# Three attention layers and a whitening layer on one core: the next input's first block normalised in one step, its halves split one step sooner

## The chip, the core and the metric

One core of a Trainium2 chip runs the whole program in one launch. Its engines each run their own list of instructions and meet at semaphores: TensorE (PE, matmuls; its weight loads stand apart as PEld), VectorE (DVE), ScalarE (ACT), GpSimd (POOL) and SyncE (SP), which here only starts DMA transfers. The metric is the device time of one execution in microseconds (us), less is better, as a median over runs.

## What is computed

The input is eight images of 256 channels and 1024 positions. Two multi-head attention layers follow each other, then a single-head one, then a whitening and colouring step. The change touches the two multi-head layers alone. One of them is, for each image:

```python
h = _group_norm(xf, gn_gamma, gn_beta)
qkv = jnp.einsum('oc,bcn->bon', w_qkv, h) + b_qkv[None, :, None]
sim = jnp.einsum('bhdi,bhdj->bhij', q, k) * scale
attn = jax.nn.softmax(sim, axis=-1)
out = jnp.einsum('bhij,bhdj->bhid', attn, v)
out = jnp.einsum('oc,bcn->bon', w_out, out) + b_out[None, :, None]
return out.reshape(b, c, height, width) + x
```

There are 8 heads of 32 channels, and `_group_norm` uses 32 groups of 8 channels. The normalised image `h` is what Q, K and V are projected from.

## The kernel before, in words

`multi_head_layers` goes through 16 units, one for each image and layer (`MHA_UNITS`); units 0 to 14 are a loop on every engine, and unit 15 is written out behind it. A unit treats two groups of four heads (`s` = 0, 1), and each group takes 16 steps. A step covers one quarter of the queries and two blocks of keys, and each engine has a fixed part in it:

- TensorE, in this order: one `burst` (line 694, four products whose maxima are wanted later), the scores of heads 0 and 1 (`scores`, line 704), then `attend` for the step two back (lines 716 and 721), the scores of heads 2 and 3, and at most one `item`: a projection that belongs to a neighbouring unit. Items are placed by the tables `ITEM_AT` and `OUT_AT`: V in steps 2 and 3, O (the output projection of the unit before, lines 678 to 680) in steps 5 to 8, Q in steps 9 and 10, K in steps 11 and 12.
- ScalarE, per step: four exponentials (line 511), one for each head's scores. Some steps add a copy of the attention sums (`take_avs`, line 529), a rounding (`high_part`, line 534) or a V copy (line 522).
- GpSimd, per step: `add_pair` (line 437), the sum of the two key blocks' probabilities, which `attend` needs two steps later. Some steps add `divide` (line 443) and `low_part` (line 449).
- VectorE, per step: the maximum of a burst (line 849), and what takes an item out of PSUM.

Scores and items share three PSUM banks in turn (`RING = 3`). TensorE may write the next one only when the one three places back has been read, by ScalarE for scores and V and by VectorE for the rest (`wait_bank`, line 623). So in step 5 the scores of head 3 wait for the exponential of head 0 of the same step, and item O waits for that of head 1.

While a unit runs, the normalised image of the next unit is prepared, in two blocks of 128 channels (k = 0, 1). For each block ScalarE makes two passes over 128x1024 elements: part 0 writes the half-precision image `h_part[0]` (line 546; the trace names this buffer `shared`), part 1 writes the full-precision `h_full` (line 548). GpSimd then subtracts the two (`split_h`, line 424) for `h_part[1]`, the low half. Item Q of step 9 is the first to read them:

```python
if kind == "Q" and i == 0 and s == 0:
    pe.wait_ge(h_split, u * CB + 2 * CB)
```

These are lines 806 and 807: TensorE waits there until both blocks are split. The order of all this is set by the tables `NORM_AT` (line 143), which says in which step ScalarE does which (block, part) behind its last exponential, and `SPLIT_AT` (line 144), which says in which step GpSimd does which block's subtraction, behind that step's `add_pair`, `divide` and `low_part`. No scheduler stands between these tables and the engines' lists: what they say is the order in which the instructions are issued.

Of the kernel before, what the change touches and what calls it, by code (L numbers as in the profile page):

```python
# [22 lines left out]
B = 8  # L23
# [116 lines left out]
STATS_STEPS = (2, 3)  # L140
STATS_ITEM = 6
BURST_STEP = 13
NORM_AT = {4: (0, 0), 5: (0, 1), 6: (1, 0), 7: (1, 1)}
SPLIT_AT = {6: 0, 8: 1}
CHAIN_FROM = 8
BIAS_STEP = 2

# [8 lines left out]
def is_last(u):  # L156

    return isinstance(u, int) and u == MHA_UNITS - 1


def item_at(s, step, last):

    if step in ITEM_AT:
        kind = ITEM_AT[step][0]
        if last and (kind in "QK" or s == 1):
            return None
        return ITEM_AT[step]
    if s == 0:
        return OUT_AT.get(step)
    return ("G", 0) if step == STATS_ITEM and not last else None  # L170
# [82 lines left out]
def multi_head_layers(nc, t, x_in, w_in, vec_in):  # L253

    X, vec, eps, gmat, ident = t["X"], t["vec"], t["eps"], t["gmat"], t["ident"]
    with ExitStack() as ctx:
# [81 lines left out]
        def ring_index(u, s, step, tile):  # L338

            return u * RING_UNIT + (len(FIRST_RING) + ring_place(s, step, tile, is_last(u)))  # L340

        def bank_of(s, step, tile, last):
            return ring_ps[:, (len(FIRST_RING) + ring_place(s, step, tile, last)) % RING, :]
# [15 lines left out]
        def step_count(u, s, step):  # L359

            return u * (NG * STEPS) + (s * STEPS + step + 6)

        def quarter_count(u, s, quarter):

            return u * (NG * QUARTERS) + (s * QUARTERS + quarter + 2)
# [55 lines left out]
        def _(pool):  # L421
            def split_h(n, k):
                pool.wait_ge(h_made, n * CB + (k + 1))
                nc.gpsimd.tensor_tensor(h_part[1][:, k, :], h_full[:, k, :], h_part[0][:, k, :], ALU.subtract).then_inc(h_split, 1)  # L424
# [51 lines left out]
            def unit(u):  # L476
                last = is_last(u)
                chain = None
                for s in range(NG):
                    for step in range(STEPS):  # L480
# [5 lines left out]
                        if last:  # L486
                            continue
                        if s == 0 and step in SPLIT_AT:
                            split_h(u + 1, SPLIT_AT[step])
                        if s == 1 and step == STATS_STEPS[-1]:  # L490
# [13 lines left out]
        @block.scalar  # L504
        def _(act):
            def exponentials(u, s, step, g):

                if g == 0:
                    act.wait_ge(step_done, step_count(u, s, step - 4))
                act.wait_ge(ring_full, ring_index(u, s, step, g) + 1)  # L510
                nc.scalar.activation(probs[step % 4][:, g, :], bank_of(s, step, g, is_last(u)), ACT.Exp,  # L511
                                     scale=HEAD_SCALE).then_inc(act_free, 1)

            def high(bank, count, out, bias, half):

                act.wait_ge(ring_full, count)
                nc.scalar.activation(out[:, half * HALF:(half + 1) * HALF], bank, ACT.Identity,
                                     bias=bias).then_inc(high_made, 1)

            def take_v(bank, count, s, half):  # L520
                act.wait_ge(ring_full, count)
                nc.scalar.copy(v_keys[s][:, half * JB // 2:(half + 1) * JB // 2, :],
                               bank.rearrange("p (j d) -> p j d", d=P)).then_inc(act_free, 1)

            def take_avs(steps, z, parity):

                act.wait_ge(step_done, steps)
                act.wait_ge(att_low, z)
                nc.scalar.copy(avs_sb[parity][:], avs_ps[:]).then_inc(avs_taken, 1)  # L529

            def high_part(z, parity, s, quarter):
                act.wait_ge(att_made, z + 1)
                at = slice(quarter * QUARTER, (quarter + 1) * QUARTER)
                nc.scalar.copy(att_part[0][:, s, at], avs_sb[parity][:, 0:QUARTER]).then_inc(att_high, 1)

            def norm_ready(n, k, part):

                act.wait_ge(gn["link"], (n + 1) * CHAIN_LINKS)
                if part == 1:
                    act.wait_ge(h_split, (n - 1) * CB + (k + 1))  # L540

            def norm(b, n, k, part):

                scale, bias = gn["small"][:, 4, k:k + 1], gn["small"][:, 5, k:k + 1]
                if part == 0:
                    nc.scalar.activation(h_part[0][:, k, :], X[:, b, k, :], ACT.Identity, scale=scale, bias=bias)
                    return
                nc.scalar.activation(h_full[:, k, :], X[:, b, k, :], ACT.Identity, scale=scale,
                                     bias=bias).then_inc(h_made, 1)

            nc.scalar.activation(credit[:, 4:5], gmat[:, 0:1], ACT.Exp).then_inc(act_free, ACT_CREDIT)
            act.wait_ge(x_loaded[0], 16)
            act.wait_ge(gn["link"], CHAIN_LINKS)
            for k in range(CB):
                for part in range(2):
                    norm(0, 0, k, part)
            act.wait_ge(vec_loaded, 16)
            act.wait_ge(zero_made, 6)
            bias = [[vec[:, 0, BQ, s:s + 1], vec[:, 0, BK, s:s + 1]] for s in range(NG)]
            for s in range(NG):  # L560
                first = 1 if s == 0 else 8
                if s == 1:
                    act.wait_ge(stacked, 16 * STACK_DMAS)
                for i in range(2 * IH):
                    high(ring_ps[:, (first + i) % RING, :], first + i + 1, (q_high[s], k_high[s])[i // IH],
                         bias[s][i // IH], i % IH)
                if s == 0:
                    for half in range(IH):
                        take_v(ring_ps[:, (5 + half) % RING, :], 5 + half + 1, 0, half)

            def unit(u):
                last = is_last(u)
                for s in range(NG):
                    for step in range(STEPS):
                        quarter = step // KEY_PAIRS - 1
                        exponentials(u, s, step, 0)
                        if step % 4 == 3:
                            if s == 0 and quarter == 0:

                                act.wait_ge(ring_full, ring_index(u, 0, 6, HG) + 1)  # L580
                            if s == 0 and quarter == 2:

                                act.wait_ge(ring_full, ring_index(u, 0, 8, HG) + 1)
                            high_part(quarter_count(u, s, quarter), quarter % 2, s if quarter >= 0 else 1 - s,
                                      quarter % QUARTERS)
                        exponentials(u, s, step, 1)
                        if step % 4 == 1:
                            take_avs(step_count(u, s, step - LAG), quarter_count(u, s, quarter), quarter % 2)
                        exponentials(u, s, step, 2)
                        if s == 0 and step in NORM_AT and not last:  # L590
                            norm_ready(u + 1, *NORM_AT[step])
                            if step == min(NORM_AT):
                                act.wait_ge(ring_full, ring_index(u, 0, 3, HG) + 1)
                        exponentials(u, s, step, 3)
                        if s == 0 and step in NORM_AT and not last:
                            norm((u + 1) % B, u + 1, *NORM_AT[step])
                        item = item_at(s, step, last)
                        if not item:
                            continue
                        kind, i = item  # L600
                        bank, count = bank_of(s, step, HG, last), ring_index(u, s, step, HG) + 1
                        if kind == "V":
                            take_v(bank, count, 1 - s, i)
            with act.Fori(0, MHA_UNITS - 1) as u:
                unit(u)
            unit(MHA_UNITS - 1)
            z = quarter_count(MHA_UNITS, 0, -1)
            take_avs(step_count(MHA_UNITS, 0, -1), z, 1)
            high_part(z, 1, 1, QUARTERS - 1)
# [1437 lines left out]
```

## Time and profile before

| | |
|---|---|
| median of 3 runs | 2805.68 us (2804.35 to 2806.93) |
| the profiled execution's own time | 2799.84 us |
| its span, first to last instruction | 2798.1 us |
| TensorE matmuls busy | 2522.2 us, 90% of the span |
| VectorE busy | 2002.8 us, 72% |
| GpSimd busy | 1726.9 us, 62% |
| ScalarE busy | 1610.1 us, 58% |
| mean granted TensorE clock | 0.968 of full speed |

The page divides the span into 40 slices and gives each engine's busy share in tenths. TensorE shows 9 (90% or more) in nearly all slices up to the 29th, which is the multi-head loop. The other engines have shares of 6 to 8 there, so they have room in every step, but each has its own order, and what is late in it can still hold TensorE. An engine's share says nothing on that; the holes in TensorE's row of time, and what ended each, do. Matmuls overlap in the array, so that the trace's duration of one is longer than the distance to the next; the length of a hole is read best from the starts.

### The profile page before, as it was taken

The page shows a single profiled execution, that of the slowest core. Times are in us where ns is not written, and L with a number is a line of the kernel's source. Part 1 is how long each engine was busy: PE and PEld are TensorE (multiplying, and loading weights), DVE is VectorE, ACT ScalarE, POOL GpSimd, SP SyncE. Part 2 cuts the span into 40 slices and gives each one's busy share as a digit, 9 for nine tenths or more (in the row PEclk, how much of TensorE's full clock was granted, in tenths as well). Part 3 has the DMA queues.
Part 4 walks back from the last instruction along what each step waited for, and adds up shares of the span by engine and source line. Part 5 has one row for each costly group of instructions (what it writes and reads, how often), then busy time and mean ns, then how long its engine had stood idle before and what let it go on. Part 6 is the DMA issues. An engine that isn't in the chain of part 4 may idle for free. (4 is left out here: it accounts for less than half of the span.)

```text
span 2798.1 us, 68946 instructions
## 1 busy us (share of the span) xinstructions
PE 2522.2 (90%) x25182; PEld 1336.1 (48%) x25182; DVE 2002.8 (72%) x2363; ACT 1610.1 (58%) x2858; POOL 1726.9 (62%) x1148
## 2 busy tenths in 40 slices
PE   3699999999999999999999999999978999996988
PEld 1244444444444444444444444444444544543986
DVE  5787878778787878878787877878626676663444
ACT  1366666666666666666666666666644556554202
POOL 3277767777776777777777777777773343332320
PEclk8799999999999999999999999999999999998989
DMA  4011111111111111111111111111102434445423
GB/s 173 24 25 25 24 25 37 29 31 24 25 24 25 28 26 43 24 25 24 25 24 25 43 25 29 24 25 24 39 1 44 81 74 79 83 76 123 102 62 120
DMA packets 211833, 125.32 MB, mean 45 GB/s; under 512 B 149696, under 2 KB 182464, under 8 KB 211136
## 3 DMA queue, kind: packets, MB, share of 16 engines
q1 hardware_dynamic: 211520, 120.94, 18.4%
q8 instruction: 222, 3.64, 0.6%
q14 instruction: 91, 0.75, 0.1%
HBM read 28.33 MB, written 8.39 MB: 13 GB/s over the span
## 5 line engine op out<-in xcount | busy, mean ns | idle before, releaser
L437 POOL TENSOR_TENSOR pair_sum<-probs 128x1024 f32<-128x1024 f32 x512 | 1212.5, 2368 | 551.6 <-ACT probs L511 551.6
L511 ACT ACTIVATE probs<-ring_ps 128x512 f32<-128x512 f32 x2048 | 1112.0, 600 | 600.3 <-PE ring_ps L704 596.0
L849 DVE TENSOR_REDUCE part_max<-quad_ps 128x4 f32<-128x2048 f32 x512 | 1169.5, 2284 | 225.6 <-PE quad_ps L694 220.7
L704 PE MATMUL ring_ps<-q_stack,k_stack 97*128 97x256 f16 x4096 | 642.7, 278 | 7.6 <-ACT probs L511 5.9
L716 PE MATMUL avs_ps<-probs,v_keys 128*32 128x256 f32 x8224 | 559.8, 390 | 2.2 <-POOL pair_sum L437 2.2
L704 PEld LDWEIGHTS ring_ps<-q_stack,k_stack 97*128 97x128 f16 x4096 | 306.4, 98 | 389.7 <-issue 221.1
L694 PE MATMUL quad_ps<-k_high,q_high 32*128 32x512 f16 x2048 | 208.4, 397 | 132.8 <-DVE part_max L849 91.8
L721 PE MATMUL avs_ps<-pair_sum,ones 128*32 128x256 f32 x4112 | 319.7, 383 | 0.0
L716 PEld LDWEIGHTS avs_ps<-probs,v_keys 128*32 128x32 f32 x8224 | 216.5, 110 | 204.5 <-issue 103.5
L1207 POOL TENSOR_TENSOR prob_part<-prob,prob_part 128x1024 f16<-128x1024 f32 x64 | 136.2, 2129 | 268.3 <-ACT prob_part L1261 268.3
L694 PEld LDWEIGHTS quad_ps<-k_high,q_high 32*128 32x128 f16 x2048 | 51.9, 91 | 283.6 <-DVE part_max L849 187.5
L1357 PE MATMUL s_ps<-hs_part,qs 128*128 128x512 f16 x768 | 176.1, 379 | 9.0 <-DVE X L1442 5.9
L721 PEld LDWEIGHTS avs_ps<-pair_sum,ones 128*32 128x32 f32 x4112 | 135.0, 111 | 91.4 <-issue 5.0
L1249 ACT ACTIVATE prob<-s_ps,s_neg_max 128x1024 f32<-128x1024 f32 x64 | 71.3, 1114 | 112.5 <-DVE s_neg_max L1530 112.5
L655 PE MATMUL ring_ps<-shared,W 128*128 128x512 f16 x256 | 100.4, 392 | 35.3 <-POOL shared L424 35.3
L1357 PEld LDWEIGHTS s_ps<-hs_part,qs 128*128 128x128 f16 x768 | 73.8, 98 | 98.8 <-ACT prob L1249 7.8
L881 DVE STREAM_TRANSPOSE turned_sum<-avs_sb 128x256 f32<-128x256 f32 x129 | 56.9, 441 | 89.1 <-ACT avs_sb L529 89.1
L1323 PE MATMUL item_ps<-probT,vs 128*128 128x512 f16 x272 | 104.3, 383 | 11.9 <-DMA probT<-prob_part 11.9
L529 ACT COPY avs_sb<-avs_ps 128x512 f32<-128x512 f32 x129 | 75.9, 589 | 66.1 <-PE avs_ps L721 66.1
L1254 ACT ACTIVATE prob<-prob,s_inv_sum 128x1024 f32<-128x1024 f32 x64 | 73.5, 1148 | 66.7 <-DVE s_inv_sum L1538 66.7
L1324 PE MATMUL item_ps<-probT,vs 128*128 128x512 f16 x272 | 104.2, 383 | 0.0
L1325 PE MATMUL item_ps<-probT,vs 128*128 128x512 f16 x272 | 104.1, 383 | 0.0
(262 smaller groups left out, 3312.7 us busy)
## 6 DMA issues: line engine op xcount, KB each, us to landing
q_stack<-q_high SPq DMA_DIRECT2D x256, 64.0 KB, 2.0
k_stack<-k_high SPq DMA_DIRECT2D x256, 64.0 KB, 2.0
style<-style_in SPq DMA_DIRECT2D x16, 1024.0 KB, 10.2
X<-x_in SPq DMA_DIRECT2D x8, 1024.0 KB, 15.6
q_stack<-q_low SPq DMA_DIRECT2D x128, 64.0 KB, 2.0
k_stack<-k_low SPq DMA_DIRECT2D x128, 64.0 KB, 2.0
out<-X SPq DMA_DIRECT2D x8, 1024.0 KB, 4.0
probs<-w_in SPq DMA_DIRECT2D x2, 1024.0 KB, 8.8
```

The costliest lines, as they stand in the source:

```text
L437: nc.gpsimd.tensor_tensor(pair_sum[step % 2][:], probs_of[:, :, 0:QUARTER], probs_of[:, :, QUARTER:2 * QUARTER], ALU.add).then_inc(add_don ...
L511: nc.scalar.activation(probs[step % 4][:, g, :], bank_of(s, step, g, is_last(u)), ACT.Exp, scale=HEAD_SCALE).then_inc(act_free, 1)
L694: last = nc.tensor.matmul(quad_ps[:, g, :], q_high[s][at, i * P:(i + 1) * P], k_high[s][at, half * HALF:(half + 1) * HALF], start=True, st ...
L704: last = nc.tensor.matmul(out[:, kb * QUARTER:(kb + 1) * QUARTER], k_stack[s][0:MAX_ROW + 1, g, j * P:(j + 1) * P], q_stack[s][0:MAX_ROW + ...
L716: nc.tensor.matmul(avs_ps[at, 0:QUARTER], v_keys[s][:, 2 * pair + kb, at], probs[step % 4][:, g, kb * QUARTER:(kb + 1) * QUARTER], start=( ...
L721: last = nc.tensor.matmul(avs_ps[g * D:(g + 1) * D, QUARTER:2 * QUARTER], ones[:], pair_sum[step % 2][:, g, :], start=False, stop=(pair == ...
L849: nc.vector.reduce_max(part_max[:, :, i, half], quad_ps[:], AX.X).then_inc(quad_free, 1)
L1207: nc.gpsimd.tensor_tensor(prob_part[i % 2][1][:], prob[i % 2][:], prob_part[i % 2][0][:], ALU.subtract).then_inc(prob_low, 1)
L1323: nc.tensor.matmul(out, v1, p1, start=(jb == 0), stop=False)
L1324: nc.tensor.matmul(out, v1, p2, start=False, stop=False)
L1325: last = nc.tensor.matmul(out, v2, p1, start=False, stop=(jb == JB - 1))
L1357: last = nc.tensor.matmul(s_ps[i % 2][:, half, :], q_part[e][qx][:, k, at], h_parts[e][kx][:, k, half * HALF:(half + 1) * HALF], start=(k ...
```

## The change

Two tables change, and ScalarE's unit goes through a list of entries in a step, where it had one.

```diff
-NORM_AT = {4: (0, 0), 5: (0, 1), 6: (1, 0), 7: (1, 1)}
-SPLIT_AT = {6: 0, 8: 1}
+NORM_AT = {4: ((0, 0), (0, 1)), 5: ((1, 0),), 6: ((1, 1),)}
+SPLIT_AT = {5: 0, 7: 1}
...
                         if s == 0 and step in NORM_AT and not last:
-                            norm_ready(u + 1, *NORM_AT[step])
+                            for at in NORM_AT[step]:
+                                norm_ready(u + 1, *at)
                             if step == min(NORM_AT):
                                 act.wait_ge(ring_full, ring_index(u, 0, 3, HG) + 1)
                         exponentials(u, s, step, 3)
                         if s == 0 and step in NORM_AT and not last:
-                            norm((u + 1) % B, u + 1, *NORM_AT[step])
+                            for at in NORM_AT[step]:
+                                norm((u + 1) % B, u + 1, *at)
```

ScalarE now does both passes of block 0 in step 4 and those of block 1 in steps 5 and 6; step 7 has none. GpSimd subtracts in steps 5 and 7 in place of 6 and 8. The number of passes and subtractions is the same, and TensorE's, VectorE's and SyncE's lists keep their order.

ScalarE in the loop before, from the last exponential of step 4 (probs0) on; probs1 is step 5, probs2 step 6; shared and h_full are the two passes:

```order
L510 REGISTER_ALU [waits ring_full,gn_link]
L511 ACTIVATE probs0<-ring_ps 128x512 [waits ring_full]
...
L546 ACTIVATE shared<-X,gn_small 128x1024
...
L511 ACTIVATE probs1<-ring_ps 128x512 [waits ring_full]
...
L529 COPY avs_sb0<-avs_ps 128x512 [waits att_low,step_done]
...
L511 ACTIVATE probs1<-ring_ps 128x512 [waits ring_full]
L548 ACTIVATE h_full<-X,gn_small 128x1024
...
L511 ACTIVATE probs2<-ring_ps 128x512 [waits ring_full]
...
L546 ACTIVATE shared<-X,gn_small 128x1024
...
L548 ACTIVATE h_full<-X,gn_small 128x1024
```

ScalarE at the same place now:

```order
L510 REGISTER_ALU [waits ring_full,h_split]
L511 ACTIVATE probs0<-ring_ps 128x512 [waits ring_full]
...
L546 ACTIVATE shared<-X,gn_small 128x1024
L548 ACTIVATE h_full<-X,gn_small 128x1024
...
L511 ACTIVATE probs1<-ring_ps 128x512 [waits ring_full]
...
L529 COPY avs_sb0<-avs_ps 128x512 [waits att_low,step_done]
...
L511 ACTIVATE probs1<-ring_ps 128x512 [waits ring_full]
...
L546 ACTIVATE shared<-X,gn_small 128x1024
...
L511 ACTIVATE probs2<-ring_ps 128x512 [waits ring_full]
...
L548 ACTIVATE h_full<-X,gn_small 128x1024
```

The pass that writes h_full of block 0 has moved ahead of the four exponentials of step 5, and each pass of block 1 has moved forward by one step.

GpSimd in the loop before, from step 5 (pair_sum1<-probs1) to step 9; shared<-h_full is a block's subtraction:

```order
L437 TENSOR_TENSOR pair_sum1<-probs1 128x1024 [waits step_done]
...
L443 TENSOR_TENSOR avs_sb0<-avs_sb0,inv_sum 128x256 [waits inv_made]
...
L437 TENSOR_TENSOR pair_sum0<-probs2 128x1024 [waits step_done]
L449 TENSOR_TENSOR att_part1<-avs_sb0,att_part0 128x256 [waits att_high]
...
L424 TENSOR_TENSOR shared<-h_full,shared 128x1024 [waits h_made]
...
L437 TENSOR_TENSOR pair_sum1<-probs3 128x1024 [waits step_done]
...
L437 TENSOR_TENSOR pair_sum0<-probs0 128x1024 [waits step_done]
...
L424 TENSOR_TENSOR shared<-h_full,shared 128x1024 [waits h_made]
...
L437 TENSOR_TENSOR pair_sum1<-probs1 128x1024 [waits step_done]
```

GpSimd at the same place now:

```order
L437 TENSOR_TENSOR pair_sum1<-probs1 128x1024 [waits step_done]
...
L443 TENSOR_TENSOR avs_sb0<-avs_sb0,inv_sum 128x256 [waits inv_made]
...
L424 TENSOR_TENSOR shared<-h_full,shared 128x1024 [waits h_made]
...
L437 TENSOR_TENSOR pair_sum0<-probs2 128x1024 [waits step_done]
L449 TENSOR_TENSOR att_part1<-avs_sb0,att_part0 128x256 [waits att_high]
...
L437 TENSOR_TENSOR pair_sum1<-probs3 128x1024 [waits step_done]
...
L424 TENSOR_TENSOR shared<-h_full,shared 128x1024 [waits h_made]
...
L437 TENSOR_TENSOR pair_sum0<-probs0 128x1024 [waits step_done]
...
L437 TENSOR_TENSOR pair_sum1<-probs1 128x1024 [waits step_done]
```

Block 0's subtraction now stands ahead of step 6's sum, and block 1's ahead of step 8's sum, in place of step 7's and step 9's.

## Rows read from the trace of the kernel before

**Rows 1.** Page, part 1: busy us, share of the span, instructions.

```profile
PE 2522.2 (90%) x25182; PEld 1336.1 (48%) x25182; DVE 2002.8 (72%) x2363; ACT 1610.1 (58%) x2858; POOL 1726.9 (62%) x1148
```

**Rows 2.** Waits: engine, line, released by: us in total, times, longest us.

```profile
PE quad_ps L694 <- DVE part_max L849: 91.8, 90, 4.9
...
PE quad_ps L694 <- DMA q_stack<-q_high: 41.0, 14, 3.2
...
PE ring_ps L655 <- POOL shared L424: 35.3, 16, 10.4
```

**Rows 3.** TensorE timeline, 372 to 412: start, us, line, operation, count, idle before.

```profile
378.06 0.73 PE L704 MATMUL ring_ps<-q_stack,k_stack 97*128 97x256 f16 x4
379.04 0.39 PE L678 MATMUL ring_ps<-att_part,W 128*128 128x512 f16 x1 [0.25 <-ACT probs L511]
...
382.75 0.61 PE L704 MATMUL ring_ps<-q_stack,k_stack 97*128 97x256 f16 x4
383.19 0.38 PE L678 MATMUL ring_ps<-att_part,W 128*128 128x512 f16 x1
...
389.60 1.07 PE L716 MATMUL avs_ps<-probs,v_keys 128*32 128x256 f32 x16
...
395.18 0.61 PE L704 MATMUL ring_ps<-q_stack,k_stack 97*128 97x256 f16 x4
397.45 0.39 PE L655 MATMUL ring_ps<-shared,W 128*128 128x512 f16 x1 [1.66 <-POOL shared L424]
...
401.15 0.61 PE L704 MATMUL ring_ps<-q_stack,k_stack 97*128 97x256 f16 x4
401.60 0.38 PE L655 MATMUL ring_ps<-shared,W 128*128 128x512 f16 x1
```

**Rows 4.** One line's waits (L678): releaser, us in total, times.

```profile
  ACT probs L511: 3.8, 15
```

**Rows 5.** ScalarE timeline of the same stretch.

```profile
376.61 1.24 ACT L546 ACTIVATE shared<-X,gn_small 128x1024 f16 x1
377.75 1.08 ACT L511 ACTIVATE probs<-ring_ps 128x512 f32<-128x512 f32 x2
...
380.14 1.28 ACT L548 ACTIVATE h_full<-X,gn_small 128x1024 f32 x1
381.27 1.12 ACT L511 ACTIVATE probs<-ring_ps 128x512 f32<-128x512 f32 x2
```

**Rows 6.** ScalarE timeline ahead of the loop.

```profile
20.00 1.24 ACT L546 ACTIVATE shared<-X,gn_small 128x1024 f16<-128x1024 f32 x1 [15.39 <-POOL gn_small L250]
21.14 1.23 ACT L548 ACTIVATE h_full<-X,gn_small 128x1024 f32<-128x1024 f32 x1
```

**Rows 7.** GpSimd timeline, 379 to 403.

```profile
380.45 2.39 POOL L437 TENSOR_TENSOR pair_sum<-probs 128x1024 f32<-128x1024 f32 x1 [1.20 <-ACT probs L511]
382.79 0.74 POOL L443 TENSOR_TENSOR avs_sb<-avs_sb,inv_sum 128x256 f32<-128x256 f32 x1
384.42 2.38 POOL L437 TENSOR_TENSOR pair_sum<-probs 128x1024 f32<-128x1024 f32 x1 [0.89 <-ACT probs L511]
386.75 0.67 POOL L449 TENSOR_TENSOR att_part<-avs_sb,att_part 128x256 f16<-128x256 f32 x1
...
389.47 2.37 POOL L437 TENSOR_TENSOR pair_sum<-probs 128x1024 f32<-128x1024 f32 x1
...
395.03 2.13 POOL L424 TENSOR_TENSOR shared<-h_full,shared 128x1024 f16<-128x1024 f32 x1
```

**Rows 8.** Four windows: stretch, length, busy us of each engine, granted clock, DMA.

```profile
357.10:395.51 38.41, 38.07 (x431) 19.16 (x432) 27.25 (x21) 27.46 (x49) 27.08 (x16) 0.96 0.18 41
481.12:518.05 36.93, 36.59 (x432) 18.76 (x432) 27.26 (x21) 27.46 (x49) 26.87 (x16) 1.00 0.18 42
852.98:892.49 39.51, 39.17 (x432) 19.43 (x432) 27.26 (x21) 27.57 (x49) 26.76 (x16) 0.93 0.16 39
395.50:397.45 1.95, 0.29 (x3) 0.01 (x2) 1.54 (x4) 1.39 (x3) 1.95 (x2) 1.00 0.00 0
```

## The prediction

> **What bounds the kernel now.** I read the page's shares first, then the table of waits, then the timelines of three engines through one pass of the loop, the third (unit 2). The shares say that TensorE is the engine to look at: it is busy 90% of the span, and the next one, VectorE, 72% [rows 1]. In the multi-head loop TensorE has few holes, so what is taken out of a hole shortens the run, if no other hole grows. The table of waits names the three kinds that matter there: short waits for VectorE's maxima, a wait of about 2.9 us at each of 14 restarts of the loop, which the view puts down to a DMA, and the wait of line 655, the first matmul of item Q, for GpSimd's subtraction: 35.3 us in 16 waits, the longest 10.4 us [rows 2]. That longest one lies ahead of the loop, where the first image is prepared; the other 15 have (35.3 - 10.4) / 15 = 1.66 us each, one in each unit that prepares a next image.
>
> The timeline shows the place. In step 9 the second half of the scores starts at 395.18 us and item Q at 397.45, 2.27 us later; in step 10, without a wait, the same distance is 401.60 - 401.15 = 0.45 us [rows 3]. By starts the hole is 2.27 - 0.45 = 1.82 us a unit. GpSimd shows why: the subtraction of block 1 begins at 395.03 and takes 2.13 us, so it ends at 397.16, behind the sum of step 8 [rows 7]. ScalarE had the operand ready long before (its last pass is in step 7).
>
> There is a second, smaller hole, in step 5. From the second half of the scores to item O it takes 379.04 - 378.06 = 0.98 us, in step 6 it is 383.19 - 382.75 = 0.44 us: 0.54 us of slip, released by an exponential [rows 3]. It recurs in all 15 units [rows 4]. The pass that writes the half-precision block 0 stands ahead of step 5's exponentials, these free the PSUM banks late, and TensorE waits. This hole decides the case, as the change puts a second pass in the same place.
>
> **What the change does, part by part.**
>
> *The earlier subtractions (GpSimd).* I follow GpSimd's list in its new order with today's durations, and let everything from step 5 on start 1.13 us later, for the reason given below [rows 7]. The sum of step 5 starts at 380.45 + 1.13 = 381.58, divide follows at 383.92 and ends at 384.66; block 0's subtraction (2.13) ends at about 386.7. The sum of step 6 then takes 2.38 and ends at 389.05, 2.25 us later than today's 386.80. The low part (0.67) leads to 389.7, the sum of step 7 to 392.0, and block 1's subtraction ends at 394.1. Item Q would want it at 395.18 + 0.45 + 1.13 = 396.76 [rows 3]. So the wait goes, with 2.6 us to spare: -1.82 us a unit.
>
> Behind the moved subtractions stand the sums of steps 6 and 8, and TensorE waits for a sum two steps later. The sum of step 6 is wanted by the matmuls that start at 389.60 today [rows 3], at 390.73 then; it is there at 389.05. This cover is 1.7 us; if it were gone, TensorE would wait in step 8 for as long as the sum is late. The sum of step 7, ready at 392.0, is wanted a step of some 4.1 us later, and the sum of step 8 is earlier than today's order leaves it room for.
>
> *The two passes in one step (ScalarE).* A pass delays the next exponential by the distance of starts: 377.75 - 376.61 = 1.14 us for the first kind, 381.27 - 380.14 = 1.13 us for the second [rows 5]. Two passes directly behind one another do not occur in the loop. The nearest row is ahead of it, where the second starts 21.14 - 20.00 = 1.14 us after the first [rows 6], so I take 1.13 us for the added one. The bounds are 1.28 us, if its whole duration were to count [rows 5], and nothing, if TensorE had room. It has none here: the scores of head 3 and item O already start when an exponential frees their bank [rows 3], so 1.13 us more of ScalarE is 1.13 us more of hole: +1.13 us a unit, and step 5's hole grows to 1.67 us. From there ScalarE has, in each step of 4.1 us, four exponentials (1.08 for two) and one pass of 1.13, some 3.3 us, and so doesn't fall back further. The passes of block 1 move from steps 6 and 7 into 5 and 6, where they take the place of a pass that went; that costs nothing, and step 7's place falls free, where nobody waits.
>
> *What follows.* VectorE takes each item when TensorE has made it, so it is shifted with TensorE. In step 9 it loses the slack that today's hole gives it, but the next maximum is then due at the rate of step 10, which runs without a hole today [rows 3]. SyncE's transfers keep their order. The added waits on ScalarE are on counts reached in the unit before.
>
> **The sum.** -1.82 + 1.13 = -0.69 us a unit, and 15 x 0.69 = 10.4 us. With 1.28 us for the pass it would be 15 x 0.54 = 8.1 us.
>
> One more term belongs to TensorE's clock. After the hole at the loop's restart the clock falls in some passes. From restart to item Q it takes 36.93 us at a granted clock of 1.00, 38.41 us at 0.96 and 39.51 us at 0.93 [rows 8]. By the same measure three of the 14 restarts are like the first, six like the second, five like the third. So a fall costs 38.41 - 36.93 = 1.48 or 39.51 - 36.93 = 2.58 us. Which restart is spared changes with where it lies, and units that are 0.69 us shorter move all of them. If none were spared and all were of the dear kind, it would be 14 x 2.58 - 6 x 1.48 - 5 x 2.58 = 14.3 us more; if all were spared, 21.8 us less. I allow for one of the three spared ones being caught, +1.5 us.
>
> Together -10.4 + 1.5 = -8.9 us. The rows are of an execution of 2799.84 us with a span of 2798.1 us, which would come to about 2790.9; the runs' median is 2805.68 us, 5.8 us above it, and there the forecast is 2805.68 - 8.9 = 2796.8 us. Its own range is 2791 to 2801 us, from the clock term and the bounds of the pass.
>
> **The rivals.**
>
> *The wider hole of step 5 brings the clock down (slower).* The granted clock was 1.00 through today's hole of step 9 [rows 8], and step 5's would be 1.67 us, no longer than that; against the rival speaks this row, for it that a hole at the restart does lower the clock, and that step 5's hole is divided by one head's scores. If it came about in each of the 15 units at the smaller price, it would be 15 x 1.48 = 22.2 us, and the time 2805.68 - 10.4 + 22.2 = 2817.5 us. It decides from 7 falls in 15 units on, as 0.69 x 15 / 1.48 = 7.0. [...]
>
> *The second pass is hidden.* Should the banks be free in time after all, only the gain is left: 15 x 1.82 = 27.3 us, 2778.4 us. Against it speaks that step 5 has a hole already.
>
> *The gain goes elsewhere.* If the shorter units meet the restart so that the clock falls oftener or longer, by 5 to 14 us in all, the net change is within a few us: 2800 to 2809 us. For it speaks that the clock term's bounds are wider than the gain.
>
> *The wait for the subtraction stays.* If GpSimd could not have block 1 ready earlier, only the loss would be left: 15 x 1.13 = 17 us, 2822.6 us. The 2.6 us to spare speak against it.
>
> **How the numbers follow.** The forecast has 70 in 100, the gain going elsewhere 14, the hidden pass 6, the fall of the clock 6, the wait that stays 4. About 0.2%, 5.6 us, is what a measurement of this kernel can tell from no change. The forecast and the hidden pass are faster by more than that (76); the gain gone elsewhere is within it (14); the other two are slower (10). The range of 2790 to 2803 us holds the forecast's own range and half of the third rival, and leaves out the two slower ones and the hidden pass.
>
> **What would show it.** In the changed kernel's trace line 655 has no wait for line 424 in the loop, and the wait of line 678 for the exponentials grows by about 1.1 us in each of 15 units. The distance from item O of step 5 to item Q of step 9 loses 1.82 us, and GpSimd's subtractions stand behind the sums of steps 5 and 7. The prediction is wrong if a wait of `attend` (line 716) for the sums appears in step 8, if the slip of step 5 is far from 1.67 us, if the clock falls inside a unit, or if the restarts' clock takes more than the 10.4 us.

## The result, and the profile after

| | before | changed |
|---|---|---|
| median | 2797.53 us (2785.19 to 2806.93, 11 runs) | 2789.96 us (2779.42 to 2792.35, 11 runs) |
| the profiled execution | 2799.84 us | 2790.76 us |
| its span | 2798.1 us | 2789.0 us |
| mean granted TensorE clock | 0.968 | 0.967 |

The ratio is 0.9959, 95% interval 0.9945 to 0.9974: faster by 0.41% (0.26 to 0.55%), which of 2797.53 us is 11.5 us (7.3 to 15.4). The two medians themselves lie 7.57 us apart, near the lower end of that. The forecast was 2796.8 us, 8.9 us less than a base of 2805.68 us. The sign holds and the size is inside the interval, but the time is not: 2789.96 us lies 0.04 us below the range that was given, 2790 to 2803 us. Of the eleven runs of before, the three that the base was taken from are among the five slowest.

The first part of the page of the changed kernel, busy us and share of the span of each engine, is that of [rows 1] to within 4 us. No work was added or taken away:

```profile
PE 2522.1 (90%) x25182; PEld 1337.6 (48%) x25182; DVE 2003.2 (72%) x2363; ACT 1613.9 (58%) x2858; POOL 1725.8 (62%) x1148
```

The table of waits (engine and line, what released it: us in total, times, longest us). Two lines were put in, so 655 is now 657, 678 is 680, 694 is 696 and 704 is 706:

```profile
PE quad_ps L696 <- DVE part_max L851: 92.3, 90, 6.0
...
PE quad_ps L696 <- DMA q_stack<-q_high: 39.9, 14, 3.2
...
PE ring_ps L706 <- ACT probs L511: 22.1, 34, 1.1
...
PE ring_ps L657 <- POOL shared L424: 10.4, 1, 10.4
...
PE ring_ps L680 <- ACT probs L511: 3.8, 15, 0.3
```

Against [rows 2], the 16 waits for the subtraction have become one, the one ahead of the loop. Item O of step 5 waits as before [rows 4]. What has grown is the scores' own wait for an exponential: 22.1 us in 34 waits, where the table of before has

```profile
PE ring_ps L704 <- ACT probs L511: 5.9, 19, 0.6
```

That is 16.2 us in 15 waits more, 1.08 us in each unit that prepares a next image. The other two kinds are the same to 1.1 us.

TensorE in the third pass of the loop, as in [rows 3]:

```profile
378.14 0.39 PE L706 MATMUL ring_ps<-q_stack,k_stack 97*128 97x256 f16 x2
379.61 0.39 PE L706 MATMUL ring_ps<-q_stack,k_stack 97*128 97x256 f16 x2 [1.08 <-ACT probs L511]
380.26 0.39 PE L680 MATMUL ring_ps<-att_part,W 128*128 128x512 f16 x1 [0.26 <-ACT probs L511]
...
383.96 0.61 PE L706 MATMUL ring_ps<-q_stack,k_stack 97*128 97x256 f16 x4
384.41 0.38 PE L680 MATMUL ring_ps<-att_part,W 128*128 128x512 f16 x1
...
390.81 1.07 PE L718 MATMUL avs_ps<-probs,v_keys 128*32 128x256 f32 x16
...
396.39 0.61 PE L706 MATMUL ring_ps<-q_stack,k_stack 97*128 97x256 f16 x4
396.84 0.38 PE L657 MATMUL ring_ps<-shared,W 128*128 128x512 f16 x1
```

In step 9 it is 396.84 - 396.39 = 0.45 us from the scores to item Q, so the hole of 1.82 us is gone. In step 5 it is now 380.26 - 378.14 = 2.12 us from the scores to item O, where it was 0.98 [rows 3]: 1.14 us more. The scores of heads 2 and 3 no longer stand in one row of four; the second pair waits 1.08 us on its own. From item O of step 5 to item Q of step 9 it is 16.58 us, where it was 18.41.

ScalarE and GpSimd in the same stretch, to be held against [rows 5] and [rows 7]:

```profile
376.70 1.24 ACT L546 ACTIVATE shared<-X,gn_small 128x1024 f16 x1
377.83 1.24 ACT L548 ACTIVATE h_full<-X,gn_small 128x1024 f32 x1
378.97 1.08 ACT L511 ACTIVATE probs<-ring_ps 128x512 f32<-128x512 f32 x2
```

```profile
384.69 2.13 POOL L424 TENSOR_TENSOR shared<-h_full,shared 128x1024 f16<-128x1024 f32 x1
386.77 2.38 POOL L437 TENSOR_TENSOR pair_sum<-probs 128x1024 f32<-128x1024 f32 x1
...
389.78 2.37 POOL L437 TENSOR_TENSOR pair_sum<-probs 128x1024 f32<-128x1024 f32 x1
392.10 2.13 POOL L424 TENSOR_TENSOR shared<-h_full,shared 128x1024 f16<-128x1024 f32 x1
```

The second pass starts 1.13 us after the first and delays the exponentials by 378.97 - 377.83 = 1.14 us. GpSimd's sum of step 6 now starts at 386.77, that of step 7 at 389.78, and block 1's subtraction ends at 392.10 + 2.13 = 394.23, 2.6 us before item Q.

The windows from a restart to the last scores ahead of item Q, one over step 5's hole, and one from step 5 to the end of the unit (stretch, length, busy us of PE, PEld, DVE, ACT and POOL, granted clock, DMA):

```profile
357.06:396.73 39.67, 38.24 (x431) 19.30 (x432) 27.27 (x21) 27.65 (x49) 28.64 (x16) 0.96 0.17 40
850.19:891.07 40.88, 39.45 (x432) 19.55 (x433) 27.27 (x21) 27.67 (x49) 28.35 (x16) 0.92 0.16 37
378.25:380.30 2.05, 0.72 (x5) 0.16 (x5) 0.33 (x1) 2.05 (x4) 1.09 (x1) 1.00 0.00 0
375.00:477.30 102.30, 97.31 (x1109) 47.82 (x1102) 86.91 (x81) 68.88 (x128) 78.76 (x54) 1.00 0.07 17
```

Without a fall the stretch would be 36.93 us [rows 8] and 1.13 more, 38.06. It is 39.67 where the clock is down for a short while behind the restart, and 40.88 where it is down for longer. Through the new hole of step 5, and on to the end of the unit, the clock stays at 1.00.

### The profile page after: what moved, and what is told of

It is laid out like the page before. It is cut to its first block and busy times, and to the rows that moved or that the text cites. A ratio compares the mean times of both kernels' runs of the same rounds, so it can differ in the third digit from the quotient of the medians.

```text
span 2789.0 us, 68961 instructions
## 1 busy us (share of the span) xinstructions
PE 2522.1 (90%) x25182; PEld 1337.6 (48%) x25182; DVE 2003.2 (72%) x2363; ACT 1613.9 (58%) x2858; POOL 1725.8 (62%) x1148
## 5 line engine op out<-in xcount | busy, mean ns | idle before, releaser
L706 PE MATMUL ring_ps<-q_stack,k_stack 97*128 97x256 f16 x4096 | 643.5, 278 | 24.0 <-ACT probs L511 22.1
L657 PE MATMUL ring_ps<-shared,W 128*128 128x512 f16 x256 | 99.8, 390 | 10.4 <-POOL shared L424 10.4
```

The lines of the kernel that those rows point to most:

```text
L706: last = nc.tensor.matmul(out[:, kb * QUARTER:(kb + 1) * QUARTER], k_stack[s][0:MAX_ROW + 1, g, j * P:(j + 1) * P], q_stack[s][0:MAX_ROW + ...
```

## The experiments

In what follows, a "fall" is a restart of the loop behind which the clock is down for a while, seen in the length of the stretch up to item Q: about 1.6 us longer is a short fall, about 2.7 us a long one, and a restart with neither is "spared". All 14 restarts of a trace were measured in this way. The rest of a unit, from item Q to the unit's last scores, takes 80.46 to 80.48 us in every unit between two restarts, in both traces of before and both of the changed kernel; so what differs from unit to unit lies between the last scores of one unit and item Q of the next.

### The subtractions alone

The changed kernel with ScalarE's passes put back:

```diff
-NORM_AT = {4: ((0, 0), (0, 1)), 5: ((1, 0),), 6: ((1, 1),)}
+NORM_AT = {4: ((0, 0),), 5: ((0, 1),), 6: ((1, 0),), 7: ((1, 1),)}
 SPLIT_AT = {5: 0, 7: 1}
```

> GpSimd's subtractions in steps 5 and 7 as changed, ScalarE's passes left where they were (one in each of steps 4 to 7). My theory: the passes did not have to move. Block 0 is written in full precision in step 5 and block 1 in step 7, both before GpSimd gets to them (in the trace of before the pass of block 1 ends at 389.5, and GpSimd would come to it at 391). So the hole of step 9 (1.82 us) goes and the hole of step 5 stays at 0.54 us: 15 x 1.82 = 27.3 us less than before, some 16 us less than the changed kernel, plus or minus the clock at the restarts. The rival, that the subtractions can only come sooner if the passes do: a wait of line 424 for line 548 appears and part of the hole of step 9 comes back; the time is no better than the changed kernel's, 8 to 11 us less than before.

Measured: 2764.06 us against 2803.40 us of before on the same chip, ratio 0.9859 (0.9840 to 0.9878), 39.5 us less (34.2 to 44.9). TensorE in the third unit, steps 5 and 9:

```profile
374.44 0.73 PE L706 MATMUL ring_ps<-q_stack,k_stack 97*128 97x256 f16 x4
375.43 0.39 PE L680 MATMUL ring_ps<-att_part,W 128*128 128x512 f16 x1 [0.25 <-ACT probs L511]
...
391.56 0.61 PE L706 MATMUL ring_ps<-q_stack,k_stack 97*128 97x256 f16 x4
392.00 0.38 PE L657 MATMUL ring_ps<-shared,W 128*128 128x512 f16 x1
```

The hole of step 5 is the old one, 375.43 - 374.44 = 0.99 us from scores to item O, and that of step 9 is gone, 0.44 us. GpSimd and ScalarE in the fourth unit show that nothing waits for the passes:

```profile
501.98 2.13 POOL L424 TENSOR_TENSOR shared<-h_full,shared 128x1024 f16<-128x1024 f32 x1
...
507.07 2.37 POOL L437 TENSOR_TENSOR pair_sum<-probs 128x1024 f32<-128x1024 f32 x1
509.41 2.12 POOL L424 TENSOR_TENSOR shared<-h_full,shared 128x1024 f16<-128x1024 f32 x1
```

```profile
506.80 1.24 ACT L548 ACTIVATE h_full<-X,gn_small 128x1024 f32 x1
```

ScalarE's pass over block 1 ends at 506.80 + 1.24 = 508.04, and GpSimd comes to it at 509.41. In all units line 424 waits for line 548 just once, ahead of the loop, as in before. So the first theory holds, and the pass that was put into step 4 bought nothing. The gain is larger than its 27.3 us, though, and the reason is in the windows:

```profile
354.96:391.89 36.93, 36.58 (x431) 18.78 (x432) 27.26 (x21) 27.45 (x49) 28.75 (x16) 1.00 0.18 43
475.47:514.03 38.56, 38.22 (x432) 19.33 (x433) 27.28 (x21) 27.47 (x49) 28.66 (x16) 0.96 0.18 41
```

Of the 14 restarts, 5 were spared (36.93 us) and 9 had a short fall (38.56 us); none had a long one. In the trace of before it was 3, 6 and 5. By the lengths of the 14 stretches, the falls cost 14.1 us here and 22.6 us there.

### The passes alone

The changed kernel with GpSimd's subtractions put back:

```diff
 NORM_AT = {4: ((0, 0), (0, 1)), 5: ((1, 0),), 6: ((1, 1),)}
-SPLIT_AT = {5: 0, 7: 1}
+SPLIT_AT = {6: 0, 8: 1}
```

> ScalarE's passes as changed (two in step 4), GpSimd's subtractions left in steps 6 and 8. My theory: the second pass in step 4 costs TensorE 1.13 us in step 5, and the hole of step 9 stays at about 1.8 us, as GpSimd's sum of step 8, behind which the subtraction stands, is shifted along: 15 x 1.13 = 17 us slower than before. The rival, that the early passes were what removed the hole of step 9: faster than before by some 10 us, with no wait of TensorE for line 424 in the loop.

Measured: 2823.81 us, ratio 1.0070 (1.0044 to 1.0097) against the same runs of before, 19.6 us slower (12.3 to 27.2). The two holes of the third unit stand side by side in TensorE's timeline:

```profile
381.66 0.39 PE L706 MATMUL ring_ps<-q_stack,k_stack 97*128 97x256 f16 x2 [1.07 <-ACT probs L511]
382.31 0.39 PE L680 MATMUL ring_ps<-att_part,W 128*128 128x512 f16 x1 [0.26 <-ACT probs L511]
...
400.71 0.39 PE L657 MATMUL ring_ps<-shared,W 128*128 128x512 f16 x1 [1.66 <-POOL shared L424]
```

The hole ahead of item Q is the old 1.66 us to the hundredth, as GpSimd's sum ahead of the subtraction is shifted along with it (it starts at 395.97, the subtraction right behind it at 398.30), and step 5 has the new hole of 1.07 us besides. In this trace the 15 units lose 17 us more by holes than before's. Both parts of the change thus have the price that was worked out for them: a loss of 1.13 us for the passes, a gain of 1.82 us for the subtractions. Of the restarts, 1 was spared, 2 had a short fall and 11 a long one; the spared one shows the 38.06 us that were worked out above for a stretch with the second pass and no fall.

### The passes one step later

From the changed kernel:

```diff
-NORM_AT = {4: ((0, 0), (0, 1)), 5: ((1, 0),), 6: ((1, 1),)}
-SPLIT_AT = {5: 0, 7: 1}
+NORM_AT = {5: ((0, 0),), 6: ((0, 1),), 7: ((1, 0), (1, 1))}
+SPLIT_AT = {6: 0, 7: 1}
```

> ScalarE's passes one step later and two in step 7 (step 5: half-precision block 0; 6: full block 0; 7: both of block 1), GpSimd's subtractions in steps 6 and 7. My theory of step 5's hole (a pass ahead of step 5's exponentials frees the PSUM banks late) says that without a pass in step 4 the hole of step 5 is gone (-0.54 us), the hole of step 9 too (-1.82 us), and two passes in step 7 make a hole of about 0.3 us ahead of item O in step 8: -2.0 us a unit, 31 us less than before, or 3 us less than with the subtractions moved alone. The rival, that ScalarE has no room in any step for a second pass: a hole of 1.1 us as in step 5 appears in step 8, and the time is 15 x (1.82 + 0.54 - 1.13) = 18 us less than before.

Measured: 2765.08 us, ratio 0.9870 (0.9852 to 0.9888), 36.4 us less (31.4 to 41.5). TensorE in the fourth unit, steps 5 and 8:

```profile
497.78 0.61 PE L706 MATMUL ring_ps<-q_stack,k_stack 97*128 97x256 f16 x4
498.23 0.38 PE L680 MATMUL ring_ps<-att_part,W 128*128 128x512 f16 x1
...
510.21 0.61 PE L706 MATMUL ring_ps<-q_stack,k_stack 97*128 97x256 f16 x4
510.87 0.39 PE L680 MATMUL ring_ps<-att_part,W 128*128 128x512 f16 x1
```

Step 5 has no slip left (0.45 us), and step 8 has 510.87 - 510.21 = 0.66 us, a slip of 0.22. So the theory of the holes holds again: two passes in one step cost little in step 7, which lasts 4.15 us from burst to burst (503.76 to 507.91), and much in step 4, which has no item and lasts 2.85 us (372.99 to 375.84 in the changed kernel). That the length of the step is the reason fits both, and was not tried apart. The holes are 15 x (1.82 + 0.54 - 0.22) = 32.1 us shorter than before's, 4.8 us shorter than with the subtractions alone. Yet the time is not better than that version's (their intervals overlap), where 3 us less were expected: here 2 restarts were spared, 3 had a short fall and 9 a long one, 28.3 us by the lengths against 14.1. In the trace, what TensorE saved in the holes went into the clock and more; it is of the slowest of the four runs (2769.12 us).

### Before, once more

> The kernel before once more, unchanged, for a second trace of it. The runs of before lie between 2785 and 2807 us. If that spread comes from the clock after the loop's restarts, the two traces agree in every stretch without a fall, and differ at the restarts by 1.5 to 2.6 us for each fall that one has and the other has not. If it comes from transfers or from the stages behind the loop, the loop takes the same time in both and the difference lies behind it.

Measured: 2804.65 us, span 2802.9 us, 4.8 us longer than the first trace's. The waits for the subtraction are the same (35.2 us in 16). Three windows from restart to item Q:

```profile
233.14:270.08 36.94, 36.59 (x432) 18.77 (x432) 27.27 (x21) 27.47 (x49) 27.10 (x16) 1.00 0.18 43
355.42:395.23 39.81, 39.46 (x431) 19.55 (x432) 27.27 (x21) 27.57 (x49) 27.14 (x16) 0.92 0.17 40
480.78:519.30 38.52, 38.17 (x432) 19.12 (x432) 27.27 (x21) 27.47 (x49) 26.93 (x16) 0.96 0.17 40
```

1 restart was spared, 6 had a short fall, 7 a long one: 29.1 us by the lengths, against 22.6 us in the first trace, 6.5 us more. The 14 restart holes themselves are 1.8 us shorter in all (43.0 against 44.8 us by the starts). Together that is 4.7 us, and the span differs by 4.8. Behind the loop the traces agree to 0.1 us (781.3 us from the last matmul of line 685 to the end in both). So these two executions of the same kernel differ by the clock behind the restarts.

The single runs point the same way. Each comes with the mean granted clock:

```
before, one chip, us and clock:  2795.22 0.967   2797.94 0.967   2798.70 0.965   2800.57 0.966   2803.40 0.966
                                 2803.41 0.966   2804.51 0.964   2804.99 0.964   2805.08 0.964
the passes alone, the same chip: 2813.30 0.967   2821.52 0.962   2826.09 0.962   2828.21 0.961
```

Within one kernel the slower runs are in the main those with the lower clock; 2798.70 us at 0.965 is out of order.

### The changed kernel, once more

> The changed kernel once more, unchanged, for a second trace. The holes of steps 5 and 9 should be the same to 0.1 us in all (15 x 1.67 = 25 us and none). If the spread between executions is the clock's at the restarts, the two traces' loops differ by what their falls differ by (1.48 us for a short one, 2.58 for a long one), and by nothing else of more than 2 us. If it is something else, the loops differ with the falls alike.

Measured: 2792.80 us, span 2791.1 us against 2789.0. The waits:

```profile
PE ring_ps L706 <- ACT probs L511: 21.9, 34, 1.1
...
PE ring_ps L657 <- POOL shared L424: 10.4, 1, 10.4
```

The holes are the same to 0.2 us in all. The falls are the same too, 11 short and 3 long in both traces, 25.5 and 25.6 us by the lengths. The restart holes are 0.5 us longer in all, the loop begins 1.1 us later, and its first unit takes 0.5 us longer up to item Q (49.11 us against 48.61, at a granted clock of 0.86 against 0.87). By this no fall at a restart explains the 2 us between these two; most of it lies ahead of the first restart. It is within what the expectation allowed.

### The subtractions alone, once more

> The subtractions moved alone, unchanged, for a second trace. The first had 9 short falls and no long one. If that low number belongs to the unit's length, this trace has about as few (8 to 10, hardly any long), and a time of 2756 to 2766 us; if it was chance, it has 11 to 14 falls, some of them long, and the time is above 2766 us.

Measured: 2762.44 us, with 5 restarts spared and 9 short falls, 14.1 us, as in the first trace. The low number belongs to the kernel, as far as two traces can show it, and is not chance.

### Units made longer on purpose

The kernel before, with two products more in step 10:

```diff
                         elif kind in "QK":
+                            if kind == "Q" and i == 1 and s == 0:
+                                for _ in range(2):
+                                    nc.tensor.matmul(out, W1[:, after, 0, WQ:WQ + P], h_part[0][:, 0, HALF:2 * HALF], start=True, stop=True)
                             project(out, after, (WQ if kind == "Q" else WK) + s * P, i)
```

> The kernel before with two products of 128x512 more in step 10 of each of the 15 units, directly ahead of item Q's second half, which overwrites what they write; TensorE's distance from one such product to the next is 0.22 us, so each unit is 0.43 us longer and the holes stay as they are. My theory is that what the clock's falls cost hangs on where the restarts lie, and so on the length of a unit: in two traces of before 11 and 13 of the 14 restarts were followed by a fall, in that of the subtractions alone 9, all of them short. Then a longer unit changes their number too: from where the spared restarts lie in the traces so far I work out some 5 falls in place of 11 to 13, 14 us less in falls against 15 x 0.43 = 6.5 us more in matmuls, and the time 7 us shorter than before's. The rival is that a fall follows the hole at a restart whatever the units' length, and that the numbers so far were chance: 11 to 13 falls again, and 6.5 us longer than before.

Measured: 2789.25 us against 2799.40 us of before on the same chip, ratio 0.9958 (0.9939 to 0.9977): 11.8 us less (6.4 to 17.1), with 6.5 us more of matmuls. The rival falls. Three windows from restart to item Q:

```profile
607.68:644.61 36.93, 36.59 (x431) 18.77 (x432) 27.26 (x21) 27.46 (x49) 27.20 (x16) 1.00 0.18 43
730.11:767.05 36.94, 36.60 (x432) 18.77 (x432) 27.27 (x21) 27.47 (x49) 27.43 (x16) 1.00 0.18 43
357.76:397.50 39.74, 39.40 (x431) 19.55 (x432) 27.27 (x21) 27.57 (x49) 27.44 (x16) 0.92 0.17 40
```

In the traced run 5 restarts were spared, 5 had a short fall and 4 a long one, 19.2 us by the lengths; 9 falls, where 5 were expected. It was the slowest of the seven runs (2796.70 us at a clock of 0.971); the fastest took 2776.17 us at 0.976, and its falls were not seen. The restart holes were shorter in this trace as well, 39.5 us in all against 44.8 and 43.0, which takes back 3.5 to 5.3 of the 6.5 us. The table of waits shows where:

```profile
PE quad_ps L694 <- issue: 24.3, 10, 2.6
...
PE quad_ps L694 <- DMA q_stack<-q_high: 11.4, 4, 2.9
```

At 10 of the 14 restarts no transfer ends TensorE's wait any more, as it did at all 14 in before [rows 2], and there the hole is 2.63 to 2.88 us; why the transfer no longer ends it is open. That the falls cost less in this kernel than in before is borne out by this trace, by the times and by the clocks of the single runs: 0.970 to 0.976 in its seven, 0.965 to 0.970 in the twelve of before on that chip. Whether the unit's length does it or the shorter holes at the restarts is not shown, as this edit changed both.

## Why the prediction was right or wrong

**The wait of item Q: right.** 1.82 us a unit were to go and did, with 2.6 us to spare.

**The sums behind the moved subtractions: right.** That of step 6 was forecast from 386.7 to 389.05 and starts at 386.77; block 1's subtraction was to end at 394.1 and ends at 394.23 (the whole unit starts 0.08 us later in this trace). No wait of `attend` for a sum appeared in step 8.

**The second pass: its price right, its place not.** +1.13 us was forecast, +1.14 us was measured, and the pair of passes has the start distance of the pair ahead of the loop. The slip of step 5 is 2.12 - 0.45 = 1.67 us, as forecast. But the prediction looked for it in the wait of line 678, which stays at 3.8 us in 15 waits; it stands in the scores of head 3, which wait 1.08 us, and item O behind them as little as before.

**The sum of the holes: right.** 16.58 - 18.41 + 1.14 = -0.69 us a unit, 10.4 us. The experiment with the passes alone and the one with the subtractions alone give its two terms apart.

**The clock at the restarts: the term that was mis-sized.** I allowed +1.5 us, as a shift from one fixed pattern to another, with the first trace's 3, 6 and 5 as the pattern of before. Here +1.5 was 1.8 us too much: the two traces of before have 22.6 and 29.1 us in falls, those of the changed kernel 25.5 and 25.6. Between their means that is -0.3 us, which hangs on two traces of each, and -10.4 - 0.3 = -10.7 us agrees with the measured 11.5 us (7.3 to 15.4). The term varies by 6.5 us between two executions of one kernel, which the forecast did not reckon with.

**The base: the step that failed.** The prediction has it so: "the runs' median is 2805.68 us, 5.8 us above it, and there the forecast is 2805.68 - 8.9 = 2796.8 us." Three runs that agreed to 2.6 us were taken for the kernel's level. Eleven runs spread over 22 us, with a median of 2797.53. The sign was there: the profiled execution of the same kernel stood 5.8 us below the three, more than twice their spread, and the prediction put it down to nothing. Against 2797.53 us the same -8.9 us gives 2788.6, 1.3 us from the measured median. The range was drawn around the wrong level too: its lower end, 2790, was 15.7 us below the base of three, but only 7.5 below that of eleven. So it was the level that failed: it was 8.15 us too high, where the clock's term missed by 1.8 us and the holes by nothing. The two traces of before show one source of such a spread, the clock behind the restarts, with 4.8 us between them. The falls of the first three runs were not traced, so for them this is not shown; nor is it known whether the eleven ran on one chip, where beside the experiments nine runs of before on one chip lie within 9.9 us and twelve on another within 13.4.

**The rivals.** The wider hole of step 5 did not bring the clock down: 1.00 through the hole and to the end of the unit. In all nine traces of this loop the granted clock goes down to half, 1.2 GHz, at the restarts alone, from 1.3 us ahead of the restart's first matmul to 1.7 us behind it. It does not at each of them, nor by the length of the hole: one of 3.20 us (477.92 to 481.12, by the starts) was spared and one of 2.99 us (ending at 357.10) was not; with the subtractions alone one of 3.49 us (1812.58 to 1816.07) was spared, and with the longer units one of 2.63 us (975.20 to 977.83) was not. The Trainium skill's page "TensorE: Matmul & The Clock Gate", section "HAM oscillation — how this bites in real kernels", describes a loop in which the wait between two tiles is long enough to bring the clock down in every pass. In these traces that happened at 9 to 14 of 14 restarts, and in no trace behind the holes of steps 5 and 9. The second pass was not hidden, and the wait did not stay. "The gain goes elsewhere" did not come about for this change, but it did for the passes one step later, where the falls of the trace cost 14.2 us more than with the subtractions alone and the 4.8 us from the holes were lost.

**What the prediction did not ask** is whether the two halves of the change need each other. They do not, and the half that it priced as a loss could have been left out: 2764.06 us, ratio 0.9859 (0.9840 to 0.9878) to before.

## What to carry to other kernels

Price the two halves of a change apart, and ask of the one that costs whether the other needs it; here it could be read in the timelines, as the operand was ready 1.4 us before its reader came (508.04 against 509.41 with the subtractions alone). A second pass on an engine with room cost the bound engine its whole 1.13 us in a step of 2.85 us, and 0.22 us in one of 4.15 us, so place it by the step and not by the engine's share. Before a forecast in absolute time, hold the median of a few runs against the profiled execution: a difference larger than the runs' own spread says that the level is not known.

## What the runs showed that was not expected

A restart of this loop may leave TensorE's clock up or down with nearly the same hole ahead of it, and how many of the 14 fall differs from kernel to kernel: 11 and 13 in before, 14 and 14 in the changed kernel, 9 and 9 with the subtractions alone, 13 with the passes alone, 12 with them one step later, 9 with the units made longer. A kernel with 0.43 us more work in each of 15 units was 11.8 us faster (6.4 to 17.1). So a few microseconds gained in a loop of this kind can come back doubled or not at all, for a reason that the edit does not show. What decides whether one restart is spared, and what in a kernel sets their number, was not settled here.
